# A graph layer's gathers: tiles of 127 rows for tiles of 128, and GpSimd's loop over them written out

### What does this kernel compute?

```python
h = relu(layernorm(x) @ Wp.T + bp)              # 6250 x 128
hp = h ** 2
msgs = edge_weight[:, None] * hp[src]           # 106250 rows of 128, gathered by src
agg = segment_sum(msgs, dst, 6250) ** 0.5
x = x + h @ W1.T + b1 + agg @ W2.T + b2
...
# then: layernorm, attention over 131072 other edges (sorted on the chip), top-2 of 4 experts, x = x + experts
```

### Which lines change?

A tile has 127 edges (`ER`), a group 8 x 127 = 1016, and there are 106 groups, which hold 107696 edges with their padding (104 x 1024 = 106496 before). Gathers, one-hots, transposes and matmuls of the edges use 127 partitions. GpSimd's loop over pairs of groups becomes straight code for all 106 groups, whose 848 gathers read their indices directly from `srcT`; the copies into `g_idx`, the small instructions that stood between (`apart`) and their semaphore are gone. The branch for edges that lie outside of their window (`far`) is changed likewise and still uses a loop. The list of VectorE's pieces per group is the same.

```diff
-EGN = ET * P
-GG = 104
+ER = 127
+EGN = ET * ER
+GG = 106
...
-            def gather_pair(p, h, first):
-
-                for s in range(2):
-                    if not first:
-                        pool.wait_ge(mm_done, 2 * p + s - 1)
-                        if s == 1:
-                            apart(pool, 4)
-                    if s == 0:
-                        pool.tensor_copy(g_idx[:, h, :], srcT[:, bass.ds(2 * p, 2), :].rearrange("p a j -> p (a j)")
-                                         ).then_inc(idx_cp, 1)
-                        pool.wait_ge(idx_cp, p + 1)
-                        apart(pool)
-                    for j in range(ET):
-                        pool.indirect_dma_start(out=g_ring[:, s, j, :], out_offset=None, in_=hp_tab,
-                                                in_offset=bass.IndirectOffsetOnAxis(
-                                                    ap=g_idx[:, h, s * ET + j:s * ET + j + 1], axis=0)
-                                                ).then_inc(gath[s], 16)
+            def gather_group(g):
+
+                if g >= 2:
+                    pool.wait_ge(mm_done, g - 1)
+                for j in range(ET):
+                    pool.indirect_dma_start(out=g_ring[0:ER, g % 2, j, :], out_offset=None, in_=hp_tab,
+                                            in_offset=bass.IndirectOffsetOnAxis(ap=srcT[0:ER, g, j:j + 1], axis=0)
+                                            ).then_inc(gath[g % 2], 16)
...
-            gather_pair(0, 0, True)
-            with pool.Fori(0, (GG // 2 - 2) // 2) as i:
-                for k in (1, 2):
-                    gather_pair(2 * i + k, k % 2, False)
-            gather_pair(GG // 2 - 1, 1, False)
+            for g in range(GG):
+                gather_group(g)
...
-                    mm = nc.tensor.matmul(ps[:, s, 0:P], g_ring[:, s, j, :], oh_ring[:, s, j, :],
+                    mm = nc.tensor.matmul(ps[:, s, 0:P], g_ring[0:ER, s, j, :], oh_ring[0:ER, s, j, :],
...
-                    at = [cols.rearrange("p g j -> p (g j)")[:, bass.ds(g * ET + j, 1)] for cols in (relT, wT)]
-                    op = V.tensor_scalar(oh_ring[:, s, j, :], iota_row[:, :], at[0], at[1], ALU.is_equal, ALU.mult)
+                    at = [cols.rearrange("p g j -> p (g j)")[0:ER, bass.ds(g * ET + j, 1)] for cols in (relT, wT)]
+                    op = V.tensor_scalar(oh_ring[0:ER, s, j, :], iota_row[0:ER, :], at[0], at[1], ALU.is_equal, ALU.mult)
```

More of the change, by code:

```diff
@@ L100, in gnn_ffn @@
         big_h = sb("big_h", [P, 2 * NP + P])
-        ring = sb("ring", [P, 4 * EGN])
+        ring = sb("ring", [P, 4 * ET * P])
         def carve(whole, at, n):
@@ L112, in gnn_ffn @@
         featT = ring[0:HK, GT * D:GT * D + GN]
-        g_ring = ring[:, 0:2 * EGN].rearrange("p (h j f) -> p h j f", h=2, j=ET)
-        oh_ring = ring[:, 2 * EGN:4 * EGN].rearrange("p (h j f) -> p h j f", h=2, j=ET)
+        g_ring = ring[:, 0:2 * ET * P].rearrange("p (h j f) -> p h j f", h=2, j=ET)
+        oh_ring = ring[:, 2 * ET * P:4 * ET * P].rearrange("p (h j f) -> p h j f", h=2, j=ET)
         xnT = carve(big_t, 0, GT * D).rearrange("p (k n) -> p k n", k=KD)
@@ L224, in gnn_ffn @@
         far_cols = sb("far_cols", [P, 2, ET])
-        g_idx = sb("g_idx", [P, 2, 2 * ET], I32)
+        g_idx = sb("g_idx", [P, ET], I32)
         s_src = sb("s_src", [P, FC], I32)
@@ L267, in gnn_ffn @@
                                                                 sem("far_mm"), sem("far_add"), sem("agg_done"))
-        idx_cp, oh_rdy, mm_done, add_done = sem("idx_cp"), sem("oh_rdy"), sem("mm_done"), sem("add_done")
+        oh_rdy, mm_done, add_done = sem("oh_rdy"), sem("mm_done"), sem("add_done")
         gath = [sem(f"gath{i}") for i in range(2)]
@@ L480, in _ @@
                 with pool.Fori(0, GG) as g:
-                    pool.tensor_copy(g_idx[:, 0, 0:ET], srcT[:, bass.ds(g, 1), :].rearrange("p a j -> p (a j)")).then_inc(far_idx, 1)
+                    pool.tensor_copy(g_idx[0:ER, :], srcT[0:ER, bass.ds(g, 1), :].rearrange("p a j -> p (a j)")).then_inc(far_idx, 1)
                     pool.wait_ge(far_idx, g + 1)
@@ L484, in _ @@
                     for j in range(ET):
-                        pool.indirect_dma_start(out=g_ring[:, 0, j, :], out_offset=None, in_=hp_tab,
-                                                in_offset=bass.IndirectOffsetOnAxis(ap=g_idx[:, 0, j:j + 1], axis=0)
+                        pool.indirect_dma_start(out=g_ring[0:ER, 0, j, :], out_offset=None, in_=hp_tab,
+                                                in_offset=bass.IndirectOffsetOnAxis(ap=g_idx[0:ER, j:j + 1], axis=0)
                                                 ).then_inc(far_gath, 16)
@@ L552, in _ @@
                 for h in range(2):
-                    op = nc.scalar.activation(cols[:, :, 4 * h:4 * h + 4].rearrange("p g j -> p j g"),
-                                              ps[:, 2 * n + h, 0:4 * GG].rearrange("p (j g) -> p j g", g=GG), ACT.Copy)
+                    op = nc.scalar.activation(cols[0:ER, :, 4 * h:4 * h + 4].rearrange("p g j -> p j g"),
+                                              ps[0:ER, 2 * n + h, 0:4 * GG].rearrange("p (j g) -> p j g", g=GG), ACT.Copy)
                 op.then_inc(cols_ev, 1)
@@ L719, in _ @@
                 for j in range(ET):
-                    at = ps[:, 2 * n + j // 4, (j % 4) * GG:(j % 4 + 1) * GG]
-                    mm = nc.tensor.transpose(at, rows[0:GG, j * P:(j + 1) * P], ident[0:GG, 0:GG])
+                    at = ps[0:ER, 2 * n + j // 4, (j % 4) * GG:(j % 4 + 1) * GG]
+                    mm = nc.tensor.transpose(at, rows[0:GG, j * ER:(j + 1) * ER], ident[0:GG, 0:GG])
                 mm.then_inc(ge_tp, 1)
@@ L829, in _ @@
                         for j in range(ET):
-                            mm = nc.tensor.matmul(ps[:, 0, 0:P], g_ring[:, 0, j, :], oh_ring[:, 0, j, :],
+                            mm = nc.tensor.matmul(ps[:, 0, 0:P], g_ring[0:ER, 0, j, :], oh_ring[0:ER, 0, j, :],
                                                   start=(j == 0), stop=(j == ET - 1))
@@ L1263, in _ @@
                 with dve.Fori(0, GG) as g:
-                    rel = relT[:, bass.ds(g, 1), :].rearrange("p a j -> p (a j)")
-                    w = wT[:, bass.ds(g, 1), :].rearrange("p a j -> p (a j)")
-                    V.scalar_tensor_tensor(out=far_cols[:, 0, :], in0=rel, scalar=float(P) - 0.5, in1=w,
+                    rel = relT[0:ER, bass.ds(g, 1), :].rearrange("p a j -> p (a j)")
+                    w = wT[0:ER, bass.ds(g, 1), :].rearrange("p a j -> p (a j)")
+                    V.scalar_tensor_tensor(out=far_cols[0:ER, 0, :], in0=rel, scalar=float(P) - 0.5, in1=w,
                                            op0=ALU.is_ge, op1=ALU.mult)
-                    V.tensor_scalar(far_cols[:, 1, :], rel, base_all[:, bass.ds(g, 1)], None, ALU.add).then_inc(far_add, 1)
+                    V.tensor_scalar(far_cols[0:ER, 1, :], rel, base_all[0:ER, bass.ds(g, 1)], None, ALU.add).then_inc(far_add, 1)
                     with dve.Fori(0, NT) as c:
@@ L1271, in _ @@
                         dve.wait_ge(far_add, at + 1)
-                        V.tensor_tensor(oh_ring[:, 0], bc(iota_row[:, :].unsqueeze(1), [P, ET, P]),
-                                        bc(far_cols[:, 1, :].unsqueeze(2), [P, ET, P]), ALU.is_equal).then_inc(far_add, 1)
+                        V.tensor_tensor(oh_ring[0:ER, 0], bc(iota_row[0:ER, :].unsqueeze(1), [ER, ET, P]),
+                                        bc(far_cols[0:ER, 1, :].unsqueeze(2), [ER, ET, P]), ALU.is_equal).then_inc(far_add, 1)
                         dve.wait_ge(far_add, at + 2)
-                        V.tensor_tensor(oh_ring[:, 0], oh_ring[:, 0], bc(far_cols[:, 0, :].unsqueeze(2), [P, ET, P]),
+                        V.tensor_tensor(oh_ring[0:ER, 0], oh_ring[0:ER, 0], bc(far_cols[0:ER, 0, :].unsqueeze(2), [ER, ET, P]),
                                         ALU.mult).then_inc(far_oh, 1)
-                        V.tensor_scalar(far_cols[:, 1, :], far_cols[:, 1, :], -float(P), None, ALU.add).then_inc(far_add, 1)
+                        V.tensor_scalar(far_cols[0:ER, 1, :], far_cols[0:ER, 1, :], -float(P), None, ALU.add).then_inc(far_add, 1)
                         dve.wait_ge(far_mm, g * NT + c + 1)
```

### Where does the old version spend its time?

One profiled execution on the slowest core, in us unless ns is written; L12 is line 12 of the kernel. 1 busy time (PEld: TensorE's weight loads), 2 busy tenths in 40 slices (PEclk: granted clock), 3 DMA queues, 4 the chain that ended last, 5 costly groups with the idle time before them and its releaser, 6 DMA issues.

```text
span 2750.7 us, 23236 instructions
## 1 busy us (share of the span) xinstructions
PE 1433.2 (52%) x6355; PEld 1025.0 (37%) x6355; DVE 1171.3 (43%) x3143; ACT 349.7 (13%) x531; POOL 1975.8 (72%) x1963
## 2 busy tenths in 40 slices
PE   4433333432233333233348699999995877877100
PEld 3323333432222333233235365656552544544000
DVE  7676666665555555542225421221121122122288
ACT  2100000000000000000004232332321222222010
POOL 1577777778888888877754777777777777777540
PEclk8756666665555556556659899999997888988555
DMA  7121111111111111111112422221221222212575
GB/s 203 56 85 46 48 46 47 48 45 45 34 33 41 35 32 33 32 46 51 50 38 72 129 45 46 48 48 42 59 63 16 48 48 42 48 21 48 171 258 192
DMA packets 144747, 174.50 MB, mean 63 GB/s; under 512 B 61166, under 2 KB 113656, under 8 KB 144563
## 3 DMA queue, kind: packets, MB, share of 16 engines
q0 software_dynamic: 55424, 65.19, 11.9%
q1 hardware_dynamic: 76327, 76.53, 8.9%
q10 hardware_dynamic: 12940, 32.09, 3.4%
HBM read 114.90 MB, written 59.31 MB: 63 GB/s over the span
## 4 chain that ended last, share of the span: by engine, by line
issue 34%; POOL 33%; PE 16%; DVE 12%; DMA 2%; DVEq 1%; SPq 1%; ACT 1%; POOLq 0%; ACTq 0%
POOL big_h L518 27%; PE ps L780 10%; POOL ring L462 4%; DVE big_x L1541 2%; PE ps L796 2%; DVE big_t L1129 1%; DVE ring L1056 1%; DVE big_t L1130 1%; PE ps L842 1%; DMA ring<-hp_tab,g_idx 1%; PE ps L843 1%; PE ps L859 1%; PE ps L747 1%; PE ps L788 1%; SPq L321 1%
## 5 line engine op out<-in xcount | busy, mean ns | idle before, releaser
L462 POOL DMA_INDIRECT ring<-hp_tab,g_idx x832 | 1039.2, 1249 | 246.5 <-issue 229.7
L518 POOL DMA_INDIRECT big_h<-src_tab,f_idx x800 | 765.8, 957 | 239.7 <-issue 236.2
L780 PE MATMUL ps<-ring 128*128 128x128 f32 x1664 | 382.2, 423 | 899.0 <-issue 701.7
L780 PEld LDWEIGHTS ps<-ring 128*128 128x128 f32 x1664 | 358.2, 327 | 917.8 <-issue 874.8
L897 PE MATMUL ps<-big_t,big_x 128*128 (+1 forms) x896 | 382.4, 584 | 146.2 <-ACT big_x L646 126.6
L909 PE MATMUL ps<-big_x 128*112 128x256 f32 x1792 | 440.6, 389 | 10.0 <-ACT big_x L646 10.0
L1373 DVE TENSOR_TENSOR big_h<-big_h 128x128 f32<-128x128 f32 x25 | 7.3, 292 | 796.4 <-DMA big_h<-src_tab,f_idx 796.4
L909 PEld LDWEIGHTS ps<-big_x 128*112 128x112 f32 x1792 | 304.3, 177 | 104.4 <-issue 21.4
L897 PEld LDWEIGHTS ps<-big_t,big_x 128*128 128x128 f32 x896 | 178.9, 205 | 317.6 <-issue 220.9
L1064 DVE TENSOR_TENSOR big_h<-big_h,ps 128x128 f32 x104 | 30.1, 289 | 492.3 <-PE ps L780 456.6
L1056 DVE TENSOR_SCALAR ring<-iota_row,g_cols 128x128 f32<-128x128 f32 x832 | 227.4, 367 | 5.5 <-PE ps L747 3.4
(11 more groups left out here) (288 smaller groups left out, 1146.5 us busy)
## 6 DMA issues: line engine op xcount, KB each, us to landing
y_tab<-ring ACTq DMA_DIRECT2D x14, 1792.0 KB, 7.6
big_t<-y_tab SPq DMA_DIRECT2D x9, 2048.0 KB, 10.5
ring<-hp_tab,g_idx POOLq DMA_INDIRECT x832
big_h<-src_tab,f_idx POOLq DMA_INDIRECT x800, 2.4
rec_tab<-big_h SPq DMA_DIRECT2D x25, 384.0 KB
big_x<-x SPq DMA_DIRECT2D x7, 896.0 KB, 12.1
x_tab<-big_x SPq DMA_DIRECT2D x7, 896.0 KB
big_x<-x_tab SPq DMA_DIRECT2D x1, 6272.0 KB, 22.2
```

Of the source, the lines that this page charges most:

```text
L462: pool.indirect_dma_start(out=g_ring[:, s, j, :], out_offset=None, in_=hp_tab, in_offset=bass.IndirectOffsetOnAxis(ap=g_idx[:, h, s * ET + ...
L518: pool.indirect_dma_start(out=rec_in[:, s, j, :], out_offset=None, in_=src_tab, in_offset=bass.IndirectOffsetOnAxis(ap=f_idx[:, s, j:j + 1 ...
L780: mm = nc.tensor.matmul(ps[:, s, 0:P], g_ring[:, s, j, :], oh_ring[:, s, j, :], start=(j == 0), stop=(j == ET - 1))
```

### How long did it take before?

| what | before |
|---|---|
| median of 2 runs | 2759.89 us (2757.97 to 2761.82) |
| span of the profiled execution | 2750.7 us |
| POOL busy | 1975.8 us, 72% of the span |
| PE busy | 1433.2 us, 52% |
| DVE busy | 1171.3 us, 43% |
| the graph's gathers (POOL, line 462) | first starts at 94.7 us, last at 1423.5 us |
| one gather of the 832: shortest, median, longest | 938, 945, 7542 ns |

### What was predicted before the run?

GpSimd's making of gathers was taken to bound the first half. From 2760 us, 100 us for cheaper gathers and 20 us from the copies were taken off, 120 in all, giving 2640 us, range 2480 to 2870.

### Faster or slower?

The kernel now needs 65.3% more time.

| | before | after |
|---|---|---|
| median of 2 runs | 2759.89 us | 4561.43 us (4559.71 to 4563.14) |
| ratio, 95% interval | | 1.653 (1.649 to 1.657) |
| span of the profiled execution | 2750.7 us | 4561.4 us |
| one gather: shortest, median, longest | 938, 945, 7542 ns | 2544, 2548, 7332 ns |
| first gather starts | 94.7 us | 113.3 us |

The kernel became 65% slower. The page of the kernel after has these lines for the chain that ended last, the software DMA queue (packets, MB, share of 16 engines) and the two heaviest gathers; they answer to the earlier trace rows.

What follows compares the result with a forecast made beforehand.

Steps and rivals of the forecast that it cites:

- What bounds the kernel: First half of the kernel: GpSimd's making of 832 gathers, 1039 us plus 230 us of issue gaps, holds back TensorE and VectorE.
- Writing the gathers out: GpSimd's gather loop: removing a copy and two small instructions per pair of groups saves 20 to 50 us over 52 pairs.
- The price of a gather of 127 rows: GpSimd's making of gathers: dealing 127 rows to fewer DMA engines is 0.1 to 0.15 us cheaper each, 848 x 0.12 = 100 us.
- The rival: One engine takes a whole gather; making it serially adds 0.3 us each, 254 us, near 3000 us; slower by over 2%: 0.28.
- The 3.2 us: In the rival, one DMA engine's time for a whole gather: about 11.9% x 16 x 2751 / 1632 = 3.2 us.
- Two more groups: Gather stretch on GpSimd: two groups more than before cost 2 x 10.5 = 21 us.

### Why was the prediction wrong?

**What bounds the kernel: right.** The prediction said that GpSimd's making of gathers holds back the other engines in the first half. After the change the gathers and the gaps between them fill the stretch from 113.3 to 3230.7 us, and GpSimd has 68% of the chain that ended last.

**Writing the gathers out: right.** It was put at 20 to 50 us. With 128 rows and only the writing-out, the kernel took 2733.44 us against 2760.38, 27 us less.

**The price of a gather of 127 rows: wrong in sign, and the step that failed.** The prediction reasoned that a gather's price follows descriptors and packets, not bytes, which holds against bytes (rows of 512 and of 96 bytes took 945 and 957 ns), and then bet that a prime row count, dealt to fewer engines, would be cheaper by 0.1 to 0.15 us, 100 us in all. No row of before stood behind the bet. A gather went from 0.945 to 2.55 us, 1.60 us dearer. The price follows the rows that fall on the busiest engine, 8 with 128 rows and all 127 with 127: by the packet counts, each of the 16 engines is handed as many entries as the busiest one, rows or fillers of 4 bytes, and 32 packets became 272. The same code and the same 106 groups with 126 rows, which fall 9 each on 14 engines, had gathers of 0.997 us and took 2795.87 us. That one row is the main cause: 4561.43 - 2795.87 = 1766 us, of the 1802 us lost. Of it 2311.0 - 1092.8 = 1218 us are the making of 848 gathers and 811.2 - 262.8 = 548 us the idle time between them.

**The rival: right in the dealing, too small in size.** The prediction named the case that one engine takes a whole gather and GpSimd makes it serially. It put that at 0.3 us a gather and 3000 us in all; it was 1.6 us a gather, and it had neither the fillers for the other 15 engines nor the stalls. Beside it stood the Trainium skill's page "DMA: Bandwidth & Descriptors", section "Why a DMA increments its semaphore by 16 and not by 1", which gives 127 partitions one engine; the 272 packets of a gather agree. The 3.2 us that it named for one engine's work on a gather came of dividing the queue's time by 1632 transfers; the queue had 1732 (55424 packets, 32 each), which makes 3.0 us. No row of before had a gather of another row count, and a range that treats such a price as known to a few tenths was far too narrow.

**The stalls: not foreseen.** Once in every 8 gathers of 127 rows GpSimd stood still for 5.1 to 5.8 us as a rule, some 550 us in all. The stalls stay when the loop is put back (4575.74 us), and none is there with 126, 124 and 122 rows. The trace's semaphore records show what ends them. A gather raises its semaphore by 16 as it lands, and in all 106 stalls the next gather starts 0.600 to 0.605 us after the last of these increments for the gather just before; with the loop put back it is 0.599 to 0.605 us, again in 106 of 106. A landing takes 7.5 us from the gather's start (median):

```profile
DMA to landing us min/median/max: 6.6/7.5/12.4
```

So 7.5 + 0.6 less the 2.55 us of making are the 5.5 us of a stall: GpSimd stands until the gather just made has landed. Why it does so once in 8 gathers stays open. A ring of about 1024 entries would fill after 8 gathers of 128 entries, but then it would fill after every 32 gathers of 124 rows (32 entries each) and every 16 of 122 (62 each), and those have no stall.

**Two more groups: right at the old price alone, with a cost beside it.** They were put at 21 us, and no run changed their number alone. Their 16 gathers and gaps make 16 x 1.30 = 21 us with 126 rows (0.997 and 0.30 us), but some 16 x 3.3 = 53 us at the rate of the change. The 27 us of the writing-out less 21 leave 6 us, where the sum of the prediction used 20. The count of 106 also slowed the load of the edge lists, and the first gather started 19 us later, at 113.3 us (113.5 with 126 rows, also 106 groups; 92.1 to 94.5 us in the four kernels with written-out gathers and 104, 108, 110 and 112 groups). With 126 rows the two groups, the late start and 0.05 us more a gather together cost 2795.87 - 2733.44 = 62 us.

### What carries over to other kernels?

The row count of an indirect DMA should have a large divisor up to 16: in this kernel 128, 120 and 126 rows cost 0.95 to 1.0 us a gather, 124 rows 1.29, 122 rows 1.67 and 127 rows 2.55. Plain loads of 106 rows, a count whose largest such divisor is 2, ran at 52 GB/s. After a change of shape, count the packets of the queue per transfer (272 for 32 tells it at once), and look at what else the new count shapes, as the count of 106 groups did with the loads of the edge lists. Where no row of a profile has the new shape, the price is unknown, and a rule that names a mechanism deserves a range wide enough for it.

### What did the runs show that was not expected?

- GpSimd's price of a gather is 0.88 us and 0.0131 us for each row on the busiest engine, to within 0.02 us with 120, 122, 124, 126 and 127 rows (0.04 with 128). The rows on the busiest engine, 8 to 127 here, are the row count over its largest divisor up to 16.
- Away from the gathers, VectorE's one-hots lengthened: 892 ns in the mean with 127 rows, against 367 before and 352 with 126 rows, with a median of about 340 ns in all three. The chain that ended last has 3% of VectorE, so this cost little; its cause was not tested.
- The stalls are not a matter of size alone. With 128 rows, and with 120, the trace also has them, 1.7 to 2.1 us long (but for the first one before, 0.7 us), 112 gathers apart; with 126, 124 and 122 rows there are none above 0.6 us. With 120 rows and with 128 written out they end 0.5 to 0.65 us after the last landing recorded ahead of them, much as the long ones do. Two rows of the timeline with 128 rows written out:

```profile
559.25 0.94 POOL L455 DMA_INDIRECT ring<-hp_tab,g_cols  x1 [0.31 <-issue]
562.24 0.94 POOL L455 DMA_INDIRECT ring<-hp_tab,g_cols  x1 [2.04 <-issue]
```

- Loads of 106 rows issued by SyncE ran at the share of 2 of 16 DMA engines (0.13, 52 GB/s), where the stretch had 284 GB/s with 104 rows: the divisors of 106 up to 16 are 1 and 2, those of 104 reach 13. Two engines are what the largest divisor gives for 106, as it does for the gathers.
